# Returned rows of a mixture-of-experts block: the adds move from GpSimd to TensorE and VectorE

## The diff under test

GpSimd no longer adds. Four more return buffers lie in the memory of the scatter's source tiles, so twelve batches are loaded at once: 0 to 7 in the old buffers and 12 to 15 in the new ones. Batches 12 to 15 are added by TensorE in the down bank of their shared unit, by two matmuls with the identity ahead of the down projection. Batches 10 and 11 are summed by TensorE behind the last unit, each by three matmuls with the identity, and ScalarE copies the bank. VectorE adds batches 0 to 9, two adds each: 0 to 5 inside the last four units (one, two, one and two batches) and 6 to 9 behind them. The wait for the activation in a down projection stands behind the bias and the identity matmuls. Loads and stores are issued in a new order.

```diff
@@ -44,7 +44,9 @@
 
 ONE_BANK = 8
 
-EARLY = 9
+
+AT_END, IN_UNIT = 10, 12
+BESIDE = [1, 2, 1, 2]
 
 
 AHEAD = [[0], [1], [2, 3, 4], [5, 6, 7], [8, 9, 10], [11, 12], [13], [14], [15]]
@@ -206,7 +208,11 @@
         glu = [sb(f"glu{i}", [P, TOK]) for i in range(2)]
         lin = [sb(f"lin{i}", [P, TOK]) for i in range(2)]
         act = [sb(f"act{i}", [P, TOK]) for i in range(2)]
-        o_sb = [sb(f"o_sb{i}", [P, CH, D]) for i in range(NO)]
+        o_all = sb("o_all", [P, NO, CH, D])
+        o_sb = [o_all[:, i] for i in range(NO)]
+
+        o_flat = o_all[:].rearrange("p j c d -> p (j c d)")
+        back += [o_flat[:, 2 * i * TOK:2 * (i + 1) * TOK].rearrange("p (c k d) -> p c k d", k=TOP_K, d=D) for i in range(NB - IN_UNIT)]
 
         bank = [ctx.enter_context(nc.psum_tensor(f"bank{k}", [P, TOK], F32)) for k in range(8)]
 
@@ -235,10 +241,10 @@
         ga_ready, glu_ready, lin_ready, act_ready = sem("ga_ready"), sem("glu_ready"), sem("lin_ready"), sem("act_ready")
         down_mm, rows_done, weighted = sem("down_mm"), sem("rows_done"), sem("weighted")
         scattered = [sem(f"scattered{i}") for i in range(NO)]
-        back_in = [sem(f"back_in{i}") for i in range(8)]
+        back_in = [sem(f"back_in{i}") for i in range(8 + NB - IN_UNIT)]
         left_ready = sem("left_ready")
-        summed, first_added, stored = sem("summed"), sem("first_added"), sem("stored")
-        early_out, late_out = sem("early_out"), sem("late_out")
+        first_added, stored = sem("first_added"), sem("stored")
+        added, end_mm, end_out = sem("added"), sem("end_mm"), sem("end_out")
 
         def x_chunks(n):
             return acc[:, CH * n:CH * (n + 1)]
@@ -279,6 +285,10 @@
         def norms_of(r):
             k = place_of_norm[rounds[r][0]]
             return slice(k, k + len(rounds[r]))
+
+        def back_of(n):
+
+            return n % 8 if n < IN_UNIT else 8 + n - IN_UNIT
 
         def biases(u, k):
 
@@ -394,25 +404,38 @@
                     tokens_in(r + 3)
 
             def wait_out(n):
-                if n < EARLY:
-                    sp.wait_ge(early_out, n + 1)
+                if n < AT_END:
+                    sp.wait_ge(added, n + 1)
+                elif n < IN_UNIT:
+                    sp.wait_ge(end_out, n - AT_END + 1)
                 else:
-                    sp.wait_ge(late_out, n - EARLY + 1)
+                    sp.wait_ge(rows_done, unit_of_batch(n) + 1)
 
             def results_in(n):
-                if n >= 8:
+                if 8 <= n < IN_UNIT:
                     wait_out(n - 8)
-                sp.dma_start(back[n % 8][:], res_b[n]).then_inc(back_in[n % 8], 16)
+                sp.dma_start(back[back_of(n)], res_b[n]).then_inc(back_in[back_of(n)], 16)
+
+            def results_out(n):
+                wait_out(n)
+                sp.dma_start(out_b[n], x_chunks(n)).then_inc(stored, 16)
 
             for j in range(R - NO, R):
                 sp.wait_ge(scattered[j % NO], scattered_in(j))
-            for n in range(8):
+            for n in [0, IN_UNIT, 1, IN_UNIT + 1, 2, 3, IN_UNIT + 2, 4, IN_UNIT + 3, 5, 6, 7]:
                 results_in(n)
-            for n in range(NB):
-                wait_out(n)
-                if n + 8 < NB:
-                    results_in(n + 8)
-                sp.dma_start(out_b[n], x_chunks(n)).then_inc(stored, 16)
+            for n in range(NB - IN_UNIT):
+                results_in(8 + n)
+                results_out(n)
+            for n in range(NB - IN_UNIT):
+                if NB - IN_UNIT + n < sum(BESIDE):
+                    results_out(NB - IN_UNIT + n)
+                results_out(IN_UNIT + n)
+            for k in range(IN_UNIT - AT_END):
+                results_out(sum(BESIDE) + k)
+                results_out(AT_END + k)
+            for n in range(sum(BESIDE) + IN_UNIT - AT_END, AT_END):
+                results_out(n)
             sp.wait_ge(stored, 16 * NB)
 
         @block.scalar
@@ -582,8 +605,9 @@
                 gelu(u)
                 if u >= 2:
                     weigh(u - 2)
-            weigh(NU - 2)
-            weigh(NU - 1)
+            for n in range(AT_END, IN_UNIT):
+                act_e.wait_ge(end_mm, n - AT_END + 1)
+                act_e.activation(x_chunks(n), bank[n - AT_END][:].rearrange("p (c d) -> p c d", d=D), ACT.Copy).then_inc(end_out, 1)
 
         @block.vector
         def _(dve):
@@ -810,15 +834,14 @@
                     if r >= NO:
                         dve.wait_ge(scattered[r % NO], scattered_in(r - NO))
                     dve.tensor_copy(ids_of[:, r % 16], xg[r % 8][:, :, D])
-                    dve.tensor_tensor(o_sb[r % NO][:], got, b2, ALU.add).then_inc(rows_done, 1)
-
-            def add_choice(n, k):
-                if k == 0:
-                    dve.wait_ge(back_in[n % 8], 16 * (n // 8 + 1))
-                    dve.wait_ge(rows_done, unit_of_batch(n) + 1)
-                else:
-                    dve.wait_ge(first_added, n - EARLY + 1)
-                dve.tensor_tensor(x_chunks(n), x_chunks(n), back[n % 8][:, :, k], ALU.add).then_inc(late_out if k else first_added, 1)
+                    dve.tensor_tensor(o_sb[r % NO], got, b2, ALU.add).then_inc(rows_done, 1)
+
+            def add_results(n):
+                dve.wait_ge(back_in[back_of(n)], 16 * (back_of(n) != n) + 16)
+                dve.wait_ge(rows_done, unit_of_batch(n) + 1)
+                dve.tensor_tensor(x_chunks(n), x_chunks(n), back[back_of(n)][:, :, 0], ALU.add).then_inc(first_added, 1)
+                dve.wait_ge(first_added, n + 1)
+                dve.tensor_tensor(x_chunks(n), x_chunks(n), back[back_of(n)][:, :, 1], ALU.add).then_inc(added, 1)
 
             norm_stats(0, 0)
             norm_stats(0, 1)
@@ -907,11 +930,14 @@
                     table(1, [u - 4])
                 if 8 <= u < 11:
                     table(2, [u - 8])
+                if u >= NU - len(BESIDE):
+                    k = u - (NU - len(BESIDE))
+                    for n in range(sum(BESIDE[:k]), sum(BESIDE[:k + 1])):
+                        add_results(n)
             take_rows(NU - 2)
             take_rows(NU - 1)
-            for n in range(EARLY, NB):
-                add_choice(n, 0)
-                add_choice(n, 1)
+            for n in range(sum(BESIDE), AT_END):
+                add_results(n)
 
         @block.gpsimd
         def _(pool):
@@ -948,15 +974,6 @@
                     pool.indirect_dma_start(out=res,
                                             out_offset=bass.IndirectOffsetOnAxis(ap=ids_of[:, j % 16, c:c + 1], axis=0),
                                             in_=o_sb[j % NO][:, c], in_offset=None).then_inc(scattered[j % NO], 16)
-
-            def add_pair(n):
-                pool.wait_ge(back_in[n % 8], 16 * (n // 8 + 1))
-                pool.tensor_tensor(back[n % 8][:, :, 0], back[n % 8][:, :, 0], back[n % 8][:, :, 1], ALU.add).then_inc(summed, 1)
-
-            def add_routed(n):
-                pool.wait_ge(summed, n + 1)
-                pool.wait_ge(rows_done, unit_of_batch(n) + 1)
-                pool.tensor_tensor(x_chunks(n), x_chunks(n), back[n % 8][:, :, 0], ALU.add).then_inc(early_out, 1)
 
             pool.affine_select(out=causal[:], in_=causal[:], compare_op=ALU.is_ge, fill=0.0, base=0,
                                pattern=[[1, P]], channel_multiplier=-1).then_inc(pool_const, 1)
@@ -1005,9 +1022,6 @@
                     send(n, g)
             for r in range(R):
                 scatter(r)
-            for n in range(EARLY):
-                add_pair(n)
-                add_routed(n)
 
         @block.tensor
         def _(pe):
@@ -1167,11 +1181,16 @@
             def down(u):
                 kind, i = units[u]
                 r = u % 2
-                pe.wait_ge(act_ready, u + 1)
                 if u >= 2:
                     pe.wait_ge(rows_done, u - 1)
                 if kind == "s":
                     bias_rows(bank[4 + r][:].rearrange("p (c d) -> p c d", d=D), R_SB2)
+                    if i >= IN_UNIT:
+
+                        pe.wait_ge(back_in[back_of(i)], 16)
+                        for k in range(TOP_K):
+                            pe.matmul(bank[4 + r][:].rearrange("p (c d) -> p c d", d=D), ident[:], back[back_of(i)][:, :, k], start=False, stop=False)
+                pe.wait_ge(act_ready, u + 1)
                 for c in range(CH):
                     w = shared_w if kind == "s" else wt[i % NW] if kind == "t" else wq[i % 2][:, c]
                     m = pe.matmul(bank[4 + r][:, c * D:(c + 1) * D], act[r][:, c * P:(c + 1) * P], w[:, W_DOWN:W_DOWN + D],
@@ -1235,6 +1254,18 @@
                 down(u - 1)
             down(NU - 1)
 
+            def sum_batch(n):
+
+                pe.wait_ge(h_used, 2 * NU)
+                pe.wait_ge(rows_done, unit_of_batch(n) + 1)
+                pe.wait_ge(back_in[back_of(n)], 32)
+                dst = bank[n - AT_END][:].rearrange("p (c d) -> p c d", d=D)
```

(6 more changed lines are left out.)

## The program it belongs to

```python
x = x + attn(layernorm(x))
xt = layernorm(x).reshape(-1, 128)
...
idx = top_k(softmax(xt @ gate_w.T) + gate_b, 2)
...
h1 = einsum('td,efd->etf', xt, w1) + b1;  h3 = einsum('td,efd->etf', xt, w3) + b3
y = einsum('etf,edf->etd', swiglu(h1 * h3), w2) + b2
routed = einsum('te,etd->td', cw, y)
shared = swiglu((xt @ sw1.T + sb1) * (xt @ sw3.T + sb3)) @ sw2.T + sb2
return x + routed + shared
```

## The kernel as it stood

| | |
|---|---|
| median of three runs | 440.65 us |
| the profiled execution's own time | 439.47 us |
| its span in the profile | 437.7 us |
| TensorE matmul busy, share of the span | 395.0 us, 90% |
| VectorE busy | 374.1 us, 85% |
| ScalarE busy | 303.3 us, 69% |
| GpSimd busy | 292.8 us, 67% |
| VectorE, TensorE busy in 410 to 420 us | 9.83 us, 6.00 us |
| data moved in 400 to 410 us | 395 GB/s |
| data moved in 420 to 430 us | 217 GB/s |
| returned rows: first load issued, GpSimd's first add | 393.54 us, 397.44 us |
| GpSimd's last add ends | 423.7 us |
| VectorE's last add ends | 435.0 us |

### Its profile

One profiled execution on the slowest core, in us unless ns is written; L12 is line 12 of the kernel. 1 busy time (PEld: TensorE's weight loads), 2 busy tenths in 40 slices (PEclk: granted clock), 3 DMA queues, 4 the chain that ended last, 5 costly groups with the idle time before them and its releaser, 6 DMA issues.

```text
span 437.7 us, 8743 instructions
## 1 busy us (share of the span) xinstructions
PE 395.0 (90%) x2330; PEld 288.0 (66%) x2330; DVE 374.1 (85%) x1375; ACT 303.3 (69%) x704; POOL 292.8 (67%) x312
## 2 busy tenths in 40 slices
PE   7789899999999997889899999999989999999830
PEld 7577778888888784456455566677766768655420
DVE  5789999998889999889799887888877898989987
ACT  3578788889999864646677777778677687744300
POOL 4000377777777777777777777777777777766960
PEclk9899999999999999999999999999999999999975
DMA  7991128332222328732776668786768875119996
GB/s 220 311 229 33 43 75 169 77 99 79 81 75 73 101 78 229 229 127 82 219 213 179 201 182 272 264 254 212 255 216 285 272 238 192 56 48 362 371 253 168
DMA packets 61458, 77.94 MB, mean 178 GB/s; under 512 B 8928, under 2 KB 42592, under 8 KB 61408
## 3 DMA queue, kind: packets, MB, share of 16 engines
q1 hardware_dynamic: 52960, 59.92, 47.2%
q0 software_dynamic: 8448, 17.45, 11.5%
HBM read 50.45 MB, written 26.72 MB: 176 GB/s over the span
## 4 chain that ended last, share of the span: by engine, by line
PE 56%; DVE 21%; SPq 7%; issue 6%; ACT 5%; DMA 3%; POOL 0%; DVEq 0%; POOLq 0%; ACTq 0%
PE bank L1156 22%; PE bank L1177 7%; PE bank L1151 6%; PE bank L1016 4%; PE bank L1070 4%; DVE stats L602 3%; PE bank L1101 2%; DMA arena<-wpack 2%; DVE acc L649 2%; SPq L328 2%; PE bank L1132 2%; SPq L329 2%; DVE arena L632 1%; DVE r_idx L676 1%; DVE acc L821 1%
## 5 line engine op out<-in xcount | busy, mean ns | idle before, releaser
L948 POOL DMA_INDIRECT res<-o_sb,ids_of x136 | 134.5, 989 | 41.5 <-issue 41.2
L942 POOL DMA_INDIRECT disp<-ynb_all,slot x96 | 95.2, 992 | 72.8 <-DVE slot L708 44.1
L1156 PE MATMUL bank<-xT,wt 128*128 128x512 f32 x160 | 75.4, 593 | 1.6 <-DMA wt<-wpack 1.6
L1156 PE MATMUL bank<-ynT,shared_w 128*128 128x512 f32 x128 | 58.9, 595 | 0.0
L530 ACT ACTIVATE o_sb<-o_sb,xg_all 128x128 f32<-128x128 f32 x136 | 43.2, 390 | 0.3
L799 DVE SCALAR_TENSOR_TENSOR act<-lin,glu 128x512 f32<-128x512 f32 x50 | 40.1, 801 | 1.6
L1156 PEld LDWEIGHTS bank<-xT,wt 128*128 128x128 f32 x160 | 27.3, 191 | 21.0 <-issue 15.8
L942 POOL DMA_INDIRECT disp<-xg_all,slot x32 | 31.9, 996 | 9.8 <-issue 9.8
L521 ACT ACTIVATE glu<-gate_act 128x512 f32<-128x512 f32 x50 | 31.3, 626 | 7.9 <-DVE gate_act L781 7.8
L1156 PEld LDWEIGHTS bank<-ynT,shared_w 128*128 128x128 f32 x128 | 22.5, 191 | 19.6 <-issue 19.1
L515 ACT ACTIVATE xT<-bank 128x512 f32<-128x512 f32 x34 | 20.3, 598 | 15.4 <-PE bank L1016 14.9
(11 more groups left out here) (219 smaller groups left out, 992.3 us busy)
## 6 DMA issues: line engine op xcount, KB each, us to landing
wt<-wpack SPq DMA_DIRECT2D x20, 386.0 KB, 4.2
arena<-wpack SPq DMA_DIRECT2D x20, 386.0 KB, 4.3
xg_all<-disp SPq DMA_DIRECT2D x25, 260.0 KB, 4.1
ynb_all<-wpack SPq DMA_DIRECT2D x16, 386.0 KB, 4.3
acc<-in_x SPq DMA_DIRECT2D x16, 256.0 KB, 5.4
arena<-res SPq DMA_DIRECT2D x8, 512.0 KB, 5.6
xg_all<-res SPq DMA_DIRECT2D x8, 512.0 KB, 5.9
out<-acc SPq DMA_DIRECT2D x16, 256.0 KB, 3.9
```

What stands on the lines that cost most here:

```text
L942: pool.indirect_dma_start(out=disp, out_offset=bass.IndirectOffsetOnAxis(ap=slot[:, n, k, c:c + 1], axis=0), in_=ynb[b][:, k, c], in_offse ...
L948: pool.indirect_dma_start(out=res, out_offset=bass.IndirectOffsetOnAxis(ap=ids_of[:, j % 16, c:c + 1], axis=0), in_=o_sb[j % NO][:, c], in ...
L1156: pe.matmul(bank[k][:], w[:, k * P:(k + 1) * P], x, start=True, stop=True).then_inc(up_mm, 1)
```

## A guess before measuring

The prediction took VectorE, slowed by GpSimd's additions, to hold the end from 405 us. Its terms, -8.1 + 4.1 + 0.4 - 0.8 = -4.4 us, gave 436.2 us, between 434.2 and 438.9.

## Measured

Run time went down by 0.85%.

The changed kernel took 436.8 us, the median of nine runs (434.15 to 438.19), against 440.14 us before (nine runs, 438.9 to 442.07). The ratio is 0.9915, with a 95% interval of 0.9888 to 0.9941: 0.85% faster. It compares the means (440.19 and 436.44 us, 3.7 us apart); the medians lie 3.3 us apart. The profiled execution took 438.19 us with a span of 436.4 us, so it lies at the upper end of that range.

What follows compares the result with a forecast made beforehand.

Steps and rivals of the forecast that it cites:

- Nothing changes up to about 400 us: Kernel up to about 400 us: claimed unchanged; only the last units and the sums behind them change.
- VectorE held the end before: Kernel before, from 405 us: VectorE was claimed to hold the chain, to the last add at 435.0 us.
- The slowed instructions give back 8.1 us: VectorE, last ten units, without GpSimd additions: activations give back 3.9 us, clamps 3.2, other clamps about 1, together 8.1 us.
- Six more adds cost 4.1 us: VectorE adds ten batches in place of seven: six more adds of 0.69 us, costing 4.1 us.
- TensorE's pace of about 6.3 us: Last four units: two 512-column additions each, 1.7 us a unit, make TensorE's pace about 6.3 us; VectorE's averages 6.1 us.
- the slow course of 448 us: TensorE waits for returned rows, its clock halves, pace becomes 8 us a unit, time 448 us; chance of slower 0.06.
- the 0.4 us of new waits: Last four units: TensorE and VectorE each wait a little for the other, costing 0.4 us in all.
- the 0.8 us of clock: Last down projection, 1.72 us at half clock before, should take 0.9 us with TensorE kept busy, giving 0.8 us.
- The two batches summed behind the units do not end the kernel: Behind the last unit: two sums cost TensorE about 5.2 us beside VectorE's last eight adds, 5.5 us, so end nothing.
- The transfers, 12.6 MB, fit before 430 us: Transfers from 393.5 us on: 12.6 MB claimed to fit before 430 us, with no term in the sum.

## Looking back

### Why the prediction was right

The forecast was 436.2 us in 434.2 to 438.9, measured were 436.8 us; it forecast 4.4 us less, and the means lie 3.7 us apart. **The main cause of the gain is that additions on GpSimd no longer slow VectorE's instructions.** With GpSimd's additions only narrowed to a sixteenth, in the old kernel, so that most of the sum of batches 0 to 8 is left out, the time fell to 434.74 us (ratio 0.9866); with 18 additions of idle data put back on GpSimd in the changed kernel, which nothing waits for, it rose to 446.97 us (ratio 1.0134). In the last stretch the mean activation on VectorE went from 1187 to 700 ns and the mean clamp from 868 to 450 ns.

What the Trainium skill states in "SBUF — State Buffer", section "Who interferes with whom", fits: a VectorE instruction with two SBUF inputs contends with a GpSimd instruction that reads SBUF, as does one in a two-port mode, which a tensor_scalar can enter. The traces agree: beside those 18 additions the adds with both inputs in SBUF took 1.63 to 1.75 us in place of 0.69 and the clamp ahead of the activation 1.47 to 1.49 us in place of 0.45, while the adds with one input in a PSUM bank stayed at 0.68 us. The runs show what slows and by how much; that it is the ports was not tested apart.

Step by step, where unit 47 is the third last of 50 units and "the tail" runs from the start of its up projection on TensorE to the end of the span:

- Nothing changes up to about 400 us: right as far as the change goes. The trace after the change began the tail 2.4 us later, 2.1 us of it from a stretch at 210 to 221 us, and a trace of the old code shows the same slow stretch.
- VectorE held the end before: right. It took 5.8 to 5.9 us a unit, it was busy for 30.8 us of the tail's 35.9 us, and TensorE waited for its activation.
- The slowed instructions give back 8.1 us: a mis-sized term. Compared at the same ten instructions they gave back 10 x (1187 - 700) ns = 4.9 us for the activation, 4.2 us for the clamp and about 1.4 us for the other clamp, 10.4 us together. In the tail VectorE was busy for 30.8 us before and 25.6 us after; with 4.1 us of new adds that makes 9.3 us given back there. The prediction had subtracted the mean of the whole kernel (801 and 549 ns). That mean held the slowed instructions itself and was no undisturbed duration: without the last ten, the other 40 activations averaged (40.1 - 11.9) / 40 us = 705 ns and the clamps (27.5 - 8.7) / 40 us = 470 ns.
- Six more adds cost 4.1 us: right, an add took 684 to 692 ns.
- TensorE's pace of about 6.3 us with its additions in the shared units: right, 6.27 us, and it does not undo the gain. VectorE's side of it was put too high: it took 3.6 us a unit and 1.3 us a batch, 5.6 us on average, and not 4.0 us, 1.4 us and 6.1 us. So the units are now TensorE's. Between the start of the tail and its last add VectorE idled for 2.0 us, against 2.4 us before: 0.4 us less, the balance of the 0.4 us of new waits and the 0.8 us of clock that were forecast. TensorE did not wait for returned rows, so the slow course of 448 us did not come about.
- TensorE kept busy keeps its clock, worth 0.8 us: right in the trace. The last down projection took 0.91 us at a granted clock of 1.00. Before it took 1.72 us, in a window (420 to 425 us) with a mean granted clock of 0.54, after TensorE had been busy for only 1.99 us from 415 to 420 us. It shows in VectorE's wait for it, 0.4 us against 1.8 us.
- The two batches summed behind the units do not end the kernel: right for the sums alone. TensorE's took 5.3 us, and ScalarE copied the last bank by 431.62 us, 0.25 us ahead of VectorE's last add. But the store of batch 11 waits for that copy, and the stores of 8 and 9 stood behind it.
- The transfers, 12.6 MB, fit before 430 us and cost nothing: the missed step, a term put at nothing. They ran to 435.6 us, and the kernel ended 4.5 us behind VectorE's last add and not 2.7, which gave 1.8 us back. Their rate was not the limit all along, for they stood still from 423 to 424.5 us; it was at the end that they came together. A store moves at about 290 GB/s, so each needs 0.9 us, and three (batches 11, 8, 9) were left for the end, since the store of 8 stood behind that of 11. With the stores of batches 12 and 13 moved ahead the queue ran empty at 428 us and the distance was still 4.3 us; with four earlier stores left out altogether it was 4.4 us, so the mass of earlier stores is not the cause. With all stores in the order of readiness it was 3.6 us. What makes up the remaining 0.9 us over 2.7 was not tried; two stores still come together there.

VectorE's last add came 5.6 us nearer to the start of the tail: 9.3 us given back, 4.1 us of new adds, and 0.4 us less idle time. Less the 1.8 us at the stores, the 3.7 us of the tail remain, but for rounding. The two misses had opposite signs, 1.2 us more gain from the slowed instructions and 1.8 us given back at the stores. The mechanism was right, but that the forecast of 4.4 us came so near is in part luck.

TensorE's share is what makes the change pay. With its six batches added by VectorE too, GpSimd still idle, the kernel took 441.14 us (ratio 1.001 to before). The tail took 35.9 us before, 28.6 us with GpSimd's work nearly gone, 36.9 us with all batches on VectorE, and in the changed kernel 32.2 us with six of sixteen on TensorE.

### What to carry to other kernels

An add moved to an idle GpSimd is not free when VectorE is the limit: 18 of them here lengthened VectorE's work by 12.7 us (busy 379.8 us against 367.1), 0.7 us each, as much as the same add costs on VectorE (0.69 us). To price the end of such contention, compare the slowed instructions with the same instructions outside of it, never with a mean that holds both. When results come from several engines, issue the stores in the order in which they become ready, for in one queue a store that waits holds all behind it: here that cost 0.8 us.

### What the runs showed of the hardware

Slowing depends on where the inputs lie. Beside 18 idle GpSimd additions of about 1.45 us each, VectorE instructions of 512 fp32 columns with all tensors in SBUF took 1.47 to 1.75 us (0.43 to 0.70 alone), while scalar_tensor_tensor and tensor_tensor with one tensor input in PSUM kept 0.68 to 0.75 us. One kind stood between: a clamp with its tensors in SBUF that followed an instruction with a PSUM input took 0.69 to 0.72 us. In the changed kernel the transfers ran at 417 GB/s from 405 to 410 us, when returned rows were loaded and the first stores began, but stores of 256 KB alone stayed at 264 to 306 GB/s in slices of half a microsecond from 425 to 435 us, although the DMA engines were busy throughout.
